# First loop of a two-block transformer kernel: the second attention's weights folded by head pair, from 64 rows per head, with VW transposed by DMA and one power for two layer norms

## The chip, the core and the metric

The kernel runs on one core of a Trainium2 chip. The metric is the device time of one execution in microseconds. TensorE, VectorE, ScalarE and GpSimd (POOL in the profile) each take their instructions in order; SyncE (SP) issues most of the DMAs. Engines wait for one another only through semaphores.

## What is computed

`x` is 4 batches of 1024 tokens of 256 values (32 tiles of 128 tokens), `ctx` 4 batches of 77 keys (L = 77). Weights are plain matrices; all of it is float32.

```python
x = x + attention0(layernorm(x), ctx)      # one head, hidden 256, key mask
x = x + ffn0(layernorm(x))                 # token shift, sigmoid gate, squared relu
x = x + attention1(layernorm(x), ctx)      # 16 heads of 64, additive mask
x = x + ffn1(layernorm(x))                 # 8-bit fake-quantised, gated silu, 704 hidden
# attention1, for head h of batch b:
#   scores = x Wq[:, h] (ctx[b] Wk[:, h])^T / 8;  out += softmax(scores) (ctx[b] Wv[:, h]) Wo[h, :]
```

## The kernel before

Attention1 is run on folded weights. For each batch and head, G = Wq[:, h] (ctx Wk[:, h])^T / 8 (256 x 77) gives the scores straight from the normalised x, and VW = (ctx Wv[:, h]) Wo[h, :] (77 x 256) gives the output straight from the probabilities. Both are kept as a pair of float16 tensors, a high and a low part (`G1`, `VW1`). VW has the keys of all 16 heads (1232) on the partitions, in ten chunks of 128, so that 77 keys of a head cross chunk borders.

There are four stages: a prologue (transposes and folded weights of attention0), the first loop (attention0 and ffn0 over the 32 tiles, and beside it the folding of G and VW), attention1 over the tiles, and ffn1 for all tiles.

The first loop is a software pipeline of steps `s`. In one step the attention of tile `s` (condition `att`), the token mixing of tile `s - 1` (`mix`), the ffn of tile `s - 2` (`ffn`) and the first layer norm of tile `s + 1` (`ln1`) are in work, together with one head pair `pp` of one batch `pb` of the weight folding: 8 pairs x 4 batches = 32 units. The order within a step is written out by hand, one function `step` per engine; steps 3 to 26 are in a hardware loop of eight steps per turn, the others are written out. On each engine:

- TensorE (L1416): transposes of xn1; K and V of the pair (four matmuls of 77 columns); scores; k and r of the ffn; transposes of xn2; G (two of 154 columns, against `KTz`, which holds the two heads' keys with zeros in the other head's rows); VW (two or three of 256 columns, with `VTz` slid along the partitions); transpose of the probabilities; value matmuls of the ffn; attention output.
- ScalarE: xT1 copy (L738), relu (L743), exp (L747), tanh (L752), xT2 copy (L757), G high part (L766), VW high part (L772), probabilities' copy (L777).
- VectorE: K and V placed with their zeros (L1073, L1077), score plus bias (L1087), LN2 normalise (L1057), LN1 statistics (L1042), maximum (L1097), LN1 aggregate and eps (L1047, L1053), reciprocal (L1104), G low part (L1111), LN1 normalise (L1057), mixing in four pieces (L1123), x after attention (L1129), VW low part (L1135), LN2 statistics (L1042), y2 (L1146), LN2 aggregate and eps.
- GpSimd: column carried over (L585), square (L593), power of LN1 (L570), difference dx of the token shift (L601), power of LN2 (L570), x after the ffn (L608). In step 2 the maxima of the weights are shared first (`partition_all_reduce`, L577), from which VectorE finds the scales and the additive mask (`find_scales`, `make_mask`).
- SP: after all pairs are done, loads of the ffn1 weights (L489 on), then the transposes of the next stage: x (L514), and the probabilities' high and low part (L503, L508).

A layer norm goes over two engines: VectorE adds eps to the variance (`add_eps`), and GpSimd raises the sum to -1/2 (`rstd`).

## Time and profile before

| | us |
|---|---|
| median of 3 runs (lowest, highest) | 649.98 (647.2, 650.73) |
| the profiled execution | 648.28 |
| its span, first to last instruction | 646.4 |
| busy in the span: TensorE, VectorE, ScalarE, GpSimd | 546.6, 499.3, 377.9, 371.8 |

The first loop lies between about 30 and 286 us, attention1 between about 286 and 546, ffn1 after it. The profile names an instruction by its line, writes PE for a matmul, PEld for a weight load, DVE for VectorE, ACT for ScalarE, POOL for GpSimd, and SPq for what SP issues. A float32 matmul is recorded as two passes. `[idle before <-releaser]` behind a row says how long the engine had idled and what ended it.

### The profile page before, as it was taken

How to read it: one execution, taken by the hardware profiler on the slowest of the kernel's cores; microseconds unless marked ns; L12 is line 12 of the kernel's file. 1: busy time of each engine (PE TensorE's matmuls, PEld its weight loads, DVE VectorE, ACT ScalarE, POOL GpSimd, SP SyncE). 2: the span in 40 equal slices, each digit the busy share in tenths (PEclk: the TensorE clock that was granted, in tenths of full speed). 3: DMA queues.
4: the chain of work that ended last, by engine and by line, in shares of the span. 5: the costliest groups of instructions: out<-in, count | busy, mean ns of one | idle time of the engine just before them, and what ended most of it. 6: DMA issues, size and time to landing. Idle time of an engine off the chain costs nothing.

```text
span 646.4 us, 12308 instructions
## 1 busy us (share of the span) xinstructions
PE 546.6 (85%) x3492; PEld 400.5 (62%) x3492; DVE 499.3 (77%) x1414; ACT 377.9 (58%) x992; POOL 371.8 (58%) x528
## 2 busy tenths in 40 slices
PE   3864999999999999957997899999999985689386
PEld 2643878787878778843665566767667664233164
DVE  3585887888778888846897888988989883599566
ACT  1211334333433334336798888987988873599792
POOL 2011444334443444334887899998998984499530
PEclk9956999999999999988999999999999998699789
DMA  8910000000000000041558896565675663333198
GB/s 277 348 40 0 3 1 2 0 0 0 0 0 0 0 0 2 2 134 25 108 99 137 149 167 114 113 99 99 123 116 105 100 109 63 83 82 82 36 339 276
DMA packets 134474, 55.47 MB, mean 86 GB/s; under 512 B 117214, under 2 KB 130069, under 8 KB 134421
## 3 DMA queue, kind: packets, MB, share of 16 engines
q1 hardware_dynamic: 129573, 45.36, 33.4%
q0 software_dynamic: 3744, 9.31, 4.2%
q8 instruction: 23, 0.38, 0.2%
q10 hardware_dynamic: 1104, 0.17, 0.2%
q14 instruction: 30, 0.25, 0.1%
HBM read 12.88 MB, written 4.19 MB: 26 GB/s over the span
## 4 chain that ended last, share of the span: by engine, by line
issue 26%; POOL 19%; PE 17%; DVE 15%; DMA 12%; ACT 8%; SPq 1%; DVEq 1%; POOLq 1%; ACTq 0%
PE bank L1374 16%; DMA work<-work 11%; POOL work L634 7%; DVE small L1042 3%; POOL small L570 3%; POOL work L601 3%; POOL work L625 2%; POOL small L651 2%; ACT work L901 2%; ACT work L757 1%; DVE small L1312 1%; DVE work L1057 1%; DVE work L1233 1%; DMA arena<-in_L_xattn_Wo 1%; DVE small L1201 1%
## 5 line engine op out<-in xcount | busy, mean ns | idle before, releaser
L1374 PE MATMUL bank<-arena,work 128*128 128x256 f16 (+2 forms) x1536 | 225.9, 299 | 30.2 <-DMA work<-work 30.0
L1374 PEld LDWEIGHTS bank<-arena,work 128*128 128x128 f16 x1536 | 148.7, 98 | 93.5 <-DMA work<-work 20.6
L1374 PE MATMUL bank<-work 128*128 128x256 f32 (+5 forms) x704 | 136.1, 338 | 11.4 <-POOL work L593 8.5
L570 POOL TENSOR_TENSOR small<-small 128x1 f32<-128x1 f32 x64 | 35.1, 549 | 157.6 <-DVE small L1053 157.6
L1374 PEld LDWEIGHTS bank<-work 128*128 128x128 f32 (+1 forms) x704 | 100.0, 197 | 28.6 <-issue 9.8
L634 POOL TENSOR_TENSOR work<-work 128x770 f16<-128x770 f32 x64 | 85.4, 1356 | 0.6 <-ACT work L828 0.6
L625 POOL TENSOR_TENSOR work<-work,small 128x770 f32<-128x770 f32 x64 | 79.9, 1268 | 2.7
L1201 DVE TENSOR_REDUCE small<-bank 128x5 f32<-128x385 f32 (+1 forms) x96 | 55.0, 573 | 16.8 <-PE bank L1374 16.7
L811 ACT ACTIVATE work<-bank,small 128x77 f32<-128x77 f32 x160 | 64.1, 414 | 1.1
L1042 DVE BATCH_NORM_STATS2 small<-x_sb 128x6 f32<-128x256 f32 (+1 forms) x128 | 51.0, 416 | 1.4 <-ACT arena L717 0.4
L743 ACT ACTIVATE work<-bank 128x256 f32<-128x256 f32 x32 | 12.3, 384 | 63.1 <-PE bank L1374 63.1
L1374 PE MATMUL bank<-work,arena 128*128 128x154 f32 (+3 forms) x272 | 47.8, 302 | 0.6 <-ACT work L717 0.6
L820 ACT ACTIVATE work<-work,small 128x385 f32<-128x385 f32 x64 | 41.6, 649 | 11.4 <-DVE work L1211 11.0
L828 ACT ACTIVATE work<-work 128x770 f16<-128x770 f32 x64 | 45.9, 717 | 2.7 <-POOL work L625 2.6
L1211 DVE TENSOR_TENSOR work<-bank,small 128x385 f32<-128x385 f32 x64 | 38.4, 600 | 6.8 <-DVE small L1201 0.5
L651 POOL TENSOR_TENSOR small<-small 128x2 f32<-128x2 f32 (+1 forms) x37 | 24.9, 673 | 30.3 <-DVE small L1258 20.4
L1374 PEld LDWEIGHTS bank<-work,arena 128*128 128x128 f32 x272 | 40.4, 201 | 2.9 <-issue 1.2
L1111 DVE SCALAR_TENSOR_TENSOR arena<-bank,small,arena 128x308 f32 (+1 forms) x32 | 17.2, 539 | 31.7 <-ACT arena L766 31.7
L1219 DVE TENSOR_REDUCE small<-work 128x5 f32<-128x385 f32 x64 | 37.7, 590 | 2.4 <-ACT work L820 2.2
L1057 DVE TENSOR_SCALAR work<-x_sb,small 128x256 f32 (+1 forms) x64 | 32.9, 514 | 5.7 <-POOL small L570 2.1
L738 ACT ACTIVATE work<-bank 128x256 f32<-128x256 f32 x32 | 12.3, 385 | 42.3 <-PE bank L1426 42.3
L1123 DVE SCALAR_TENSOR_TENSOR work<-work,small 128x128 f32<-128x128 f32 x128 | 36.3, 348 | 0.0
(166 smaller groups left out, 1061.8 us busy)
## 6 DMA issues: line engine op xcount, KB each, us to landing
work<-work POOLq DMA_DIRECT2D x16, 384.0 KB, 4.6
x_sb<-in_x SPq DMA_DIRECT2D x4, 1024.0 KB, 12.0
out_x<-x_sb SPq DMA_DIRECT2D x8, 512.0 KB, 5.4
work<-work POOLq DMA_DIRECT2D x7, 256.0 KB, 2.3
work<-work SPq DMA_TRANSPOSE x104, 3.4
xn<-xn POOLq DMA_DIRECT2D x3, 384.0 KB, 3.3
arena<-in_L_xattn_Wk SPq DMA_DIRECT2D x1, 1024.0 KB, 9.4
arena<-in_L_xattn_Wq SPq DMA_DIRECT2D x1, 1024.0 KB, 11.0
```

Of the source, the lines that this page charges most:

```text
L570: nc.gpsimd.tensor_tensor(rs, ve, neghalf, ALU.pow).then_inc(n[tag + "_rstd"], 1)
L625: nc.gpsimd.tensor_tensor(part, part, rec3s[:, h0:h0 + nh].unsqueeze(2).to_broadcast([P, nh, L]), ALU.mult).then_inc(n["probs3_ready"], 1)
L634: nc.gpsimd.tensor_tensor(P16[i % 2][:, 1, cols_], es[i % 2][:, cols_], P16[i % 2][:, 0, cols_], ALU.subtract).then_inc(n["P16_ready"], 1)
L651: nc.gpsimd.tensor_tensor(rs34[:, ln], ve34[:, ln], neghalf.to_broadcast([P, ln.stop - ln.start]), ALU.pow)\
L811: last = nc.scalar.activation(es[s % 2][:, h * L:(h + 1) * L], banks[3 * (s % 2)][:, h * L:(h + 1) * L], ACT.Exp, scale=unscale[:, 0:1], b ...
L820: nc.scalar.activation(part, part, ACT.Exp, scale=unscale[:, 0:1]).then_inc(n["exp3_done"], 1)
L828: nc.scalar.activation(P16[i % 2][:, 0, cols_], es[i % 2][:, cols_], ACT.Copy).then_inc(n["P16_high"], 1)
L1042: v.bn_stats(st, tile(i)).then_inc(n[tag + "_stats"], 1)
L1057: v.tensor_scalar(dst, tile(i), mv[:, 0:1], rs, ALU.subtract, ALU.mult).then_inc(n[ready], 1)
L1201: v.tensor_reduce(mx3[:, h0:h0 + nh] if q else nmx, banks[3 * (s % 2) + q][:, 0:nh * L] .rearrange("p (h k) -> p h k", h=nh), AX.X, ALU.ma ...
L1211: v.tensor_tensor(es[s % 2][:, h0 * L:(h0 + nh) * L].rearrange("p (h k) -> p h k", h=nh), banks[3 * (s % 2) + q][:, 0:nh * L].rearrange("p ...
L1374: return nc.tensor.matmul(o_, l, r, start=start, stop=stop)
```

## The change

The folding is done for all four batches at once and in other units. A unit `u` folds, for one head pair, either G or VW^T for one half (128) of the 256 channels: two matmuls of 308 columns (4 x 77), one per head, each from the 64 rows of its head in the weight and in K or V, into a bank of its own. K and V of a pair (`K1`, `V1`) come from two matmuls of 308 columns each in two of four steps, and a ScalarE copy puts them in place; `KTz`, `VTz` and `halves` are gone. G's results are in their final layout. VW comes out transposed (channels on the partitions); its high and low parts go to a ring of four chunks (`stage`), cut at chunk borders (`key_pieces`), and SP transposes each chunk into `VW1` by DMA, two DMAs per chunk, 20 in all.

Both layer norms of a step now share one eps sum and one power. LN1's statistics run two tiles ahead. The x after the ffn is added a step later. The steps are all written out, with no hardware loop. In attention1 only waits for VW's arrival are added (before the first output, and at two later places on ScalarE and VectorE). The diff, cut:

```diff
+    def key_pieces(h):
+        k0, k1 = h * L, (h + 1) * L
+        return [(j, max(k0, j * P) - j * P, min(k1, (j + 1) * P) - j * P, max(k0, j * P) - k0, min(k1, (j + 1) * P) - k0)
+    def last_head(j):
+        return min((j * P + P - 1) // L, H - 1)
...
-        VW1 = [w.rearrange("p (b j n) -> p b j n", b=B, j=NJ) for w in pair(B * NJ * D)]
+        VW1 = [w.rearrange("p (j b n) -> p j b n", b=B, j=NJ) for w in pair(B * NJ * D)]
...
-        VTz = spare[:, o:o + NP * SLOT].rearrange("p (q k) -> p q k", q=NP)
-        o += NP * SLOT
+        stage = spare[:, o:o + RING * B * NC * P].bitcast(F16)\
+            .rearrange("p (s l b c k) -> p s l b c k", s=RING, l=2, b=B, c=NC)
+        o += RING * B * NC * P
...
+        def steps1(step):
+            for s in range(-2, NT + 3):
+                step(s)
...
+        U_LAST = 4 * NP
+        def kv_of(u):
+            if 0 <= u < U_LAST and u % 4 < 2:
+                return "KV"[u % 4], u // 4
...
+        def fold_of(u):
+            if not 1 <= u <= U_LAST:
+                return None, 0, 0
+            return (("W", u // 4 - 1, 1), ("G", u // 4, 0), ("G", u // 4, 1), ("W", u // 4, 0))[u % 4]
...
+            def transpose_vw(j):
+                h = last_head(j)
+                sp.wait_ge(n1["fold_low"], 2 * (4 * (h // 2 + 1) - 1) + h % 2 + 1)
+                for l in range(2):
+                    sp.dma_start_transpose(VW1[l][:, j, :, :].rearrange("p b n -> p (b n)").rearrange("p (g n) -> p g n", n=P),
+                                           stage[:, j % RING, l, :, :, :].rearrange("p b c k -> p (b c k)"))\
+                        .then_inc(vw_landed(j)[0], 16)
+            LAST_PAIR = [j for j in range(NJ) if last_head(j) // 2 == NP - 1]
+            for j in range(LAST_PAIR[0]):
+                transpose_vw(j)
+            sp.wait_ge(n1["kv_done"], ALL_KV)
+            sp.wait_ge(n1["fold_done"], LAST_G)
...
+            for j in LAST_PAIR:
+                transpose_vw(j)
...
-                if isinstance(s, int) and s == 2:
+                if s == 2:
 
                     pool.wait_ge(n0["bounds_found"], 6)
                     nc.gpsimd.partition_all_reduce(boundsa, bounds, P, RMAX).then_inc(n0["bounds_shared"], 1)
-                if mix:
+                ln = slice(0 if is_tile(s + 1) else 1, 2 if is_tile(j) else 1)
+                if ln.start < ln.stop:
+                    pool.wait_ge(n["ln12_var_eps"], s + 2)
+                    wait(pool, n["xn1_ready"], min(s + 1, NT))
+                    wait(pool, n["xn2_ready"], j)
+                    nc.gpsimd.tensor_tensor(rs12[:, ln], ve12[:, ln], neghalf.to_broadcast([P, ln.stop - ln.start]), ALU.pow)\
+                        .then_inc(n["ln12_rstd"], 1)
+                if is_tile(m - 1):
+                    pool.wait_ge(n["y2_ready"], m)
+                    nc.gpsimd.tensor_tensor(tile(m - 1), tile(m - 1), y2, ALU.add).then_inc(n["x_after_ffn0"], 1)
...
-                if ln1:
-                    rstd(n, "ln1", s + 1, ve1, rs1)
...
-                if att:
-                    rstd(n, "ln2", s, ve2, rs2)
...
+                kind, p = kv_of(u)
+                if kind:
+                    act.wait_ge(n["kv_done"], kv_count(u))
+                    wait(act, n["fold_done"], 4 * p - 2 if kind == "K" else 4 * p)
+                    nc.scalar.activation(K1 if kind == "K" else V1, banks[7][:, 0:BL], ACT.Copy,
+                                         scale=float(DH) ** -0.5 if kind == "K" else 1.0).then_inc(n["kv_placed"], 1)
+                if is_tile(s):
+                    act.wait_ge(n["max0_ready"], s + 1)
+                    nc.scalar.activation(t0e, t0, ACT.Exp, bias=nmax0, accum_out=sum0).then_inc(n["probs0_ready"], 1)
...
-                if att:
-                    act.wait_ge(n["max0_ready"], s + 1)
-                    nc.scalar.activation(t0e, t0, ACT.Exp, bias=nmax0, accum_out=sum0).then_inc(n["probs0_ready"], 1)
...
+                if is_tile(s):
+                    act.wait_ge(n["probs0_transposed"], s + 1)
+                    nc.scalar.activation(eT0[0:L, :], banks[4][0:L, 0:P], ACT.Copy).then_inc(n["eT0_ready"], 1)
...
-                    act.wait_ge(n["g_pair_done"], m + 1)
...
-                    act.wait_ge(n["vw_done"], m + 1)
...
+                kind, p, c = fold_of(u)
+                if kind:
+                    act.wait_ge(n["fold_done"], folds(u))
+                    for e in range(2):
+                        h = 2 * p + e
+                        bank = banks[5 + e][:, 0:BL].rearrange("p (b k) -> p b k", b=B)
+                        if kind == "G":
+                            last = nc.scalar.activation(G1[0][:, :, c, h * L:(h + 1) * L], bank, ACT.Copy, scale=scales[:, 0:1])
+                        else:
+                            for cj, a0, a1, b0, b1 in key_pieces(h):
+                                if cj >= RING:
+                                    act.wait_ge(*vw_landed(cj - RING))
+                                last = nc.scalar.activation(stage[:, cj % RING, 0, :, c, a0:a1], bank[:, :, b0:b1], ACT.Copy,
+                                                            scale=scales[:, 1:2])
+                        last.then_inc(n["fold_high"], 1)
...
+                def low_parts(u):
+                    kind, p, c = fold_of(u)
+                    for e in range(2 if kind else 0):
+                        h = 2 * p + e
+                        dve.wait_ge(n["fold_high"], 2 * (folds(u) - 1) + e + 1)
+                        bank = banks[5 + e][:, 0:BL].rearrange("p (b k) -> p b k", b=B)
+                        if kind == "G":
+                            at_ = (slice(None), slice(None), c, slice(h * L, (h + 1) * L))
+                            last = v.scalar_tensor_tensor(G1[1][at_], bank, scales[:, 0:1], G1[0][at_], ALU.mult, ALU.subtract)
+                        else:
+                            for cj, a0, a1, b0, b1 in key_pieces(h):
+                                last = v.scalar_tensor_tensor(stage[:, cj % RING, 1, :, c, a0:a1], bank[:, :, b0:b1],
+                                                              scales[:, 1:2], stage[:, cj % RING, 0, :, c, a0:a1],
+                                                              ALU.mult, ALU.subtract)
+                        last.then_inc(n["fold_low"], 1)
+                if is_tile(j) or is_tile(s + 1):
+                    dve.wait_ge(n["ln12_rstd"], s + 2)
+                if is_tile(j):
+                    wait(dve, n["xn2_transposed"], j)
+                    normalise(n, "ln2", j, mv2, rs12[:, 1:2], xn2, "xn2_ready")
+                if is_tile(s + 1):
+                    wait(dve, n["xn1_transposed"], s + 1)
+                    normalise(n, "ln1", s + 1, mv1, rs12[:, 0:1], xn1, "xn1_ready")
+                low_parts(s - 2)
+                if is_tile(s):
                     dve.wait_ge(n["scores0_done"], s + 1)
                     v.tensor_tensor(t0, banks[0][:, 0:L], bias0[:, batch(s), :], ALU.add).then_inc(n["scores0_biased"], 1)
-                if ln1:
-                    stats(n, "ln1", s + 1, st1)
-                if att:
                     dve.wait_ge(n["scores0_biased"], s + 1)
                     v.tensor_reduce(nmax0, t0, AX.X, ALU.max, negate=True).then_inc(n["max0_ready"], 1)
-                if ln1:
-                    moments(n, "ln1", s + 1, st1, mv1)
-                    add_eps(n, "ln1", s + 1, mv1, ve1)
...
+                if is_tile(s):
                     dve.wait_ge(n["probs0_ready"], s + 1)
                     v.reciprocal(rec0, sum0).then_inc(n["rec0_ready"], 1)
-                if ffn:
-                    dve.wait_ge(n["g_high_placed"], m + 1)
...
-                if ln1:
-                    wait(dve, n["xn1_transposed"], s + 1)
-                    normalise(n, "ln1", s + 1, mv1, rs1, xn1, "xn1_ready")
+                prepare(s, "pieces")
+                if is_tile(j):
...
-                if ffn:
-                    dve.wait_ge(n["vw_high_placed"], m + 1)
...
+                if is_tile(s + 2):
+                    stats(n, "ln1", s + 2, st1)
+                if is_tile(s):
                     dve.wait_ge(n["x_after_attn0"], s + 1)
                     apart(dve)
                     stats(n, "ln2", s, st2)
-                if ffn:
+                if is_tile(s + 2):
+                    moments(n, "ln1", s + 2, st1, mv1)
+                if is_tile(s):
+                    moments(n, "ln2", s, st2, mv2)
+                if is_tile(s) or is_tile(s + 2):
+                    wait(dve, n["ln1_moments"], min(s + 3, NT))
+                    wait(dve, n["ln2_moments"], s + 1)
+                    ln = slice(0 if is_tile(s + 2) else 1, 2 if is_tile(s) else 1)
+                    v.tensor_scalar(ve12[:, ln], mv12[:, 1::2][:, ln], EPS, None, ALU.add).then_inc(n["ln12_var_eps"], 1)
...
-                    wait(pe, n["kv_pair_placed"], m)
-                    for w, o_ in ((Wk1s, 0), (Wv1s, L)):
...
+                kind, p = kv_of(u)
+                if kind:
+                    wait(pe, n["kv_placed"], kv_count(u) - 1)
+                    w = Wk1s if kind == "K" else Wv1s
+                    for c in range(NC):
+                        last = mm(banks[7][:, 0:BL], w[:, c, p * P:(p + 1) * P], cT[:, c, :], c == 0, c == NC - 1)
+                    last.then_inc(n["kv_done"], 1)
...
-                if ffn:
...
-                    wait(pe, n["vw_placed"], m)
-                    for e, jj in enumerate(chunks_after(pp)):
...
+                if is_tile(s):
                     pe.wait_ge(n["probs0_ready"], s + 1)
                     wait(pe, n["x_after_attn0"], s)
                     nc.tensor.transpose(banks[4][0:L, 0:P], t0e, ident[:, :]).then_inc(n["probs0_transposed"], 1)
-                if ffn:
+                kind, p, c = fold_of(u)
+                if kind:
+                    wait(pe, n["fold_low"], 2 * (folds(u) - 1))
+                    pe.wait_ge(n["kv_placed"], 2 * p + 1 if kind == "G" else 2 * p + 2)
+                    w, keys = (WqT1, K1) if kind == "G" else (Wo1s, V1)
+                    for e in range(2):
+                        rows = slice(e * DH, (e + 1) * DH)
+                        last = mm(banks[5 + e][:, 0:BL], w[rows, p, c * P:(c + 1) * P], keys[rows, :], True, True)
+                    last.then_inc(n["fold_done"], 1)
```

The order of a step on VectorE. Before, in a step that stands written out, from score plus bias to x after attention (`bank` is PSUM, `arena` holds G1 and VW1, `small` the per-token columns):

```order
L1087 TENSOR_TENSOR work<-bank,work 128x77 [waits scores0_done]
L1057 TENSOR_SCALAR work<-x_sb,small 128x256 [waits ln2_rstd,xn2_transposed]
L1042 BN_STATS small<-x_sb 128x6 [waits x_rest_loaded]
L1097 TENSOR_REDUCE small<-work 128x1 [waits scores0_biased]
L1047 BN_AGGR small<-small 128x2 [waits ln1_stats]
L1053 TENSOR_SCALAR small<-small 128x1 [waits ln1_rstd,ln1_moments]
L1104 RECIPROCAL small<-small 128x1 [waits probs0_ready]
L1111 SCALAR_TENSOR_TENSOR arena<-bank,small,arena 128x2x154 [waits g_high_placed]
L1057 TENSOR_SCALAR work<-x_sb,small 128x256 [waits ln1_rstd,xn1_transposed]
L1123 SCALAR_TENSOR_TENSOR work<-work,small 128x128 [waits r_done,shift_diff]
L1123 SCALAR_TENSOR_TENSOR work<-work,small 128x128 x3
L1129 SCALAR_TENSOR_TENSOR x_sb<-bank,small,x_sb 128x256 [waits rec0_ready,attn0_done]
```

Now, in a step with a G unit, from the eps sum to x after attention (L1172 is eps, L1177 y2; L1097 normalises LN2, then LN1; L1114 is the G low part):

```order
L1172 TENSOR_SCALAR small<-small 128x2 [waits ln2_moments,ln1_moments]
L1177 SCALAR_TENSOR_TENSOR work<-work,bank 128x256 [waits x_after_ffn0,v_done,tanh_ready]
L1097 TENSOR_SCALAR work<-x_sb,small 128x256 [waits xn2_transposed,ln12_rstd]
L1097 TENSOR_SCALAR work<-x_sb,small 128x256 [waits xn1_transposed]
L1114 SCALAR_TENSOR_TENSOR arena<-bank,small,arena 128x4x77 [waits fold_high] x2
L1133 TENSOR_TENSOR work<-bank,work 128x77 [waits scores0_done]
L1135 TENSOR_REDUCE small<-work 128x1 [waits scores0_biased]
L1139 RECIPROCAL small<-small 128x1 [waits probs0_ready]
L1147 SCALAR_TENSOR_TENSOR work<-work,small 128x128 [waits r_done,shift_diff]
L1147 SCALAR_TENSOR_TENSOR work<-work,small 128x128 x3
L1153 SCALAR_TENSOR_TENSOR x_sb<-bank,small,x_sb 128x256 [waits rec0_ready,attn0_done]
```

LN1's normalise (L1057 at the end of the first list) and the low parts (L1111) stood between the reciprocal and mixing; now they stand ahead of the score. LN1's statistics, aggregate and eps are gone from here; they stand behind x after attention.

The order of a step on ScalarE, before (first) and now (second, a step with a K or V copy, L787, and a G unit, L822):

```order
L738 ACTIVATE work<-bank 128x256 [waits xn1_transposed]
L743 ACTIVATE work<-bank 128x256 [waits k_squared,k_done]
L747 ACTIVATE work,small<-work,small 128x77 [waits max0_ready]
L752 ACTIVATE work<-bank 128x256 [waits y2_ready,r_done]
L757 ACTIVATE work<-bank 128x2x128 [waits xT2_carried,xn2_transposed]
L766 ACTIVATE arena<-bank,small 128x2x154 [waits g_pair_done]
L772 ACTIVATE arena<-bank,small 128x256 [waits vw_done]
L777 ACTIVATE work<-bank 77x128 [waits probs0_transposed]
```

```order
L780 ACTIVATE work<-bank 128x256 [waits xn1_transposed]
L787 ACTIVATE work<-bank 128x308 [waits fold_done,kv_done]
L792 ACTIVATE work,small<-work,small 128x77 [waits max0_ready]
L796 ACTIVATE work<-bank 128x256 [waits k_squared,k_done]
L801 ACTIVATE work<-bank 128x256 [waits y2_ready,r_done]
L806 ACTIVATE work<-bank 128x2x128 [waits xT2_carried,xn2_transposed]
L810 ACTIVATE work<-bank 77x128 [waits probs0_transposed]
L822 ACTIVATE arena<-bank,small 128x4x77 [waits fold_done]
L822 ACTIVATE arena<-bank,small 128x4x77
```

The relu (L743, now L796) has gone from ahead of exp (L747, L792) to behind it; the probabilities' copy (L777, L810) from behind the high parts to ahead of them.

The end of the loop on SP, now (`xn` holds the ring, L559 is the x transpose of attention1):

```order
L488 DMA arena<-in_L_ffn_w_gate 128x5x256 [waits fold_done,kv_done]
L488 DMA arena<-in_L_ffn_w_gate 64x256
L488 DMA arena<-in_L_ffn_w_up 128x5x256
L488 DMA arena<-in_L_ffn_w_up 64x256
L488 DMA arena<-in_L_ffn_w_down 128x2x704
L523 DMA_TRANSPOSE arena<-xn 128x8x128 [waits fold_low]
L523 DMA_TRANSPOSE arena<-xn 128x8x128
L523 DMA_TRANSPOSE arena<-xn 128x8x128 [waits fold_low]
L523 DMA_TRANSPOSE arena<-xn 128x8x128
L559 DMA_TRANSPOSE work<-work 128x4x128 [waits x16_ready] x2
```

Ahead of the x transpose stood only the five loads of the ffn1 weights (L488, once L457); now four transposes of VW stand between them, and the loads wait for the unit before the last two.

## Rows read from the trace of the kernel before

**Rows 1.** Windows view, first loop from the second to the last mixing; busy us, clock, DMA.

```profile
61.82:278.24 216.42, 205.13 (x1292) 171.99 (x1291) 174.00 (x621) 84.36 (x266) 90.66 (x178) 0.99 0.00 1
```

**Rows 2.** Waits view, eight steps (75.86 to 133.99 us): total us, times, longest.

```profile
POOL small L570 <- DVE small L1053: 32.5, 16, 4.1
```

**Rows 3.** Timeline, one step of the first loop: start us, us, engine, line, operation.

```profile
244.04 1.14 DVE L1123 SCALAR_TENSOR_TENSOR work<-work,small 128x128 f32<-128x128 f32 x4
...
245.09 0.48 DVE L1129 SCALAR_TENSOR_TENSOR x_sb<-bank,small,x_sb 128x256 f32<-128x256 f32 x1
...
245.49 0.48 DVE L1135 SCALAR_TENSOR_TENSOR arena<-bank,small,arena 128x256 f16<-128x256 f32 x1
...
245.88 0.42 DVE L1042 BATCH_NORM_STATS2 small<-x_sb 128x6 f32<-128x256 f32 x1
246.21 0.41 DVE L1146 SCALAR_TENSOR_TENSOR work<-work,bank 128x256 f32<-128x256 f32 x1
246.53 0.18 DVE L1047 BATCH_NORM_AGGREGATE small<-small 128x2 f32<-128x6 f32 x1
246.74 0.15 DVE L1053 TENSOR_SCALAR small<-small 128x1 f32<-128x1 f32 x1
...
246.98 0.55 POOL L570 TENSOR_TENSOR small<-small 128x1 f32<-128x1 f32 x1 [3.32 <-DVE small L1053]
...
247.26 0.23 DVE L1087 TENSOR_TENSOR work<-bank,work 128x77 f32<-128x77 f32 x1
...
247.63 0.64 DVE L1057 TENSOR_SCALAR work<-x_sb,small 128x256 f32<-128x256 f32 x1
...
248.20 0.41 DVE L1042 BATCH_NORM_STATS2 small<-x_sb 128x6 f32<-128x256 f32 x1
...
248.53 0.21 DVE L1097 TENSOR_REDUCE small<-work 128x1 f32<-128x77 f32 x1
...
248.78 0.36 ACT L747 ACTIVATE work<-work,small 128x77 f32<-128x77 f32 x1 [1.27 <-DVE small L1097]
...
249.14 0.39 ACT L752 ACTIVATE work<-bank 128x256 f32<-128x256 f32 x1
...
249.42 0.38 ACT L757 ACTIVATE work<-bank 128x256 f32<-128x256 f32 x1
...
249.94 0.61 POOL L601 TENSOR_TENSOR work<-work 128x256 f32<-128x256 f32 x1 [0.17 <-ACT work L757]
...
250.24 0.54 DVE L1111 SCALAR_TENSOR_TENSOR arena<-bank,small,arena 128x308 f16<-128x308 f32 x1 [0.81 <-ACT arena L766]
...
250.69 0.41 DVE L1057 TENSOR_SCALAR work<-x_sb,small 128x256 f32<-128x256 f32 x1
...
251.01 1.13 DVE L1123 SCALAR_TENSOR_TENSOR work<-work,small 128x128 f32<-128x128 f32 x4
```

**Rows 4.** Groups by shape, GpSimd, next stage: busy, mean ns, idle before.

```profile
L651 POOL TENSOR_TENSOR small<-small 128x2 f32<-128x2 f32 x27 | 19.3, 716 | 15.7 <-DVE small L1258 15.7
```

**Rows 5.** Timeline, same step, TensorE: value and attention matmuls.

```profile
250.11 1.48 PE L1374 MATMUL bank<-work 128*128 128x256 f32 x6
```

**Rows 6.** Timeline, VectorE, prologue: a unit of two matmuls of 308 columns.

```profile
22.44 0.48 DVE L937 TENSOR_TENSOR arena<-bank,arena 128x308 f32<-128x308 f32 x1 [0.56 <-PE bank L1374]
```

**Rows 7.** Timeline, start of the first loop: last bound search and all-reduce.

```profile
40.98 2.28 DVE L951 TENSOR_REDUCE small<-xn 128x1 f32<-128x2048 f32 x1
...
52.58 0.39 POOL L577 PARTITION_ALL_REDUCE small<-small  x1 [5.79 <-issue]
```

**Rows 8.** Timeline, end of the first loop, and SP's transposes of line 503.

```profile
284.81 0.41 DVE L1146 SCALAR_TENSOR_TENSOR work<-work,bank 128x256 f32<-128x256 f32 x1
...
289.57 1.30 SPq L514 DMA_TRANSPOSE work<-work  x1
...
L503 SPq DMA_TRANSPOSE work<-work x32: 1260/1336/2066, 306.0 to 535.8; - x32
```

**Rows 9.** Windows view, four us of the scale and mask chains.

```profile
56.00:60.00 4.00, 0.00 (x0) 0.00 (x0) 3.09 (x8) 0.90 (x3) 0.01 (x1) 0.50 0.00 0
```

241 lines of the change are left out of this document (79 added, 162 removed).

## The prediction

> **What bounds the kernel now.** I read the stage first (which engine is busy in the first loop), then who waits for whom, then one step in order of time. In the first loop TensorE is busy 205.13 of 216.42 us at a granted clock of 0.99, VectorE 174.00, ScalarE 84.36, GpSimd 90.66 [rows 1]. By share TensorE looks like the bound. The longest wait says otherwise: GpSimd waits for VectorE's `eps` sum 32.5 us in eight steps, up to 4.1 us each time [rows 2]. That wait is the place where the step's work goes round one ring. Follow it in the step from 244.04 to 251.01, a written-out one [rows 3]: mixing (L1123), x after attention (L1129), V low part (L1135), LN2 statistics, y2 (L1146), aggregate, eps, then GpSimd's power, back to VectorE to normalise LN2 (L1057), LN1 statistics, the score maximum (L1097), over to ScalarE for exp, tanh and the copy of xT2 (L757), GpSimd's difference dx (L601), G low part (L1111), LN1 normalise (L1057), and mixing again. The ring closes in 251.01 - 244.04 = 6.97 us, and no TensorE instruction ends a piece of it. VectorE takes its instructions in order, so every one that stands between two links of the ring is part of it, and every one that fills the time of a wait elsewhere is free.
>
> **What the change does to this ring.** It takes work from TensorE, which is not the limit, and some from VectorE; but it also changes the order on VectorE and ScalarE. I lay the new ring with the start-to-start distances of rows 3.
> - Mixing to x after attention 1.05; x after attention to the next 0.40; two statistics 0.33 each (245.88 to 246.21); two aggregates 0.18 and 0.21; eps to power 0.24. Together 2.74. Now it is 246.98 - 244.04 = 2.94: the V low part (0.39) and y2 (0.32) leave this part, LN1's statistics and aggregate (0.33 and 0.18) come in.
> - Power to LN2 normalise: 0.65 now with a power of 0.55. The new power has two columns where both layers are due; the later stage's power of that shape takes 0.716 [rows 4], so 0.65 + 0.17 = 0.82.
> - LN2 normalise to the next 0.57; LN1 normalise 0.32; two low parts of 308 elements at 0.45 each (250.24 to 250.69) 0.90; score plus bias 0.23; maximum to exp 0.25. Together 2.27 from LN2 normalise to exp, where it is 248.78 - 247.63 = 1.15 today. **This is the main loss, 1.12 us.** Both low parts and the LN1 normalise now stand ahead of the maximum; today they stand behind it, in time in which VectorE waits for ScalarE anyway (it idles 0.81 us ahead of the G low part).
> - exp 0.36, then relu, which stood ahead of exp in the shade and is now behind it, 0.28 (the distance of two such copies, 249.14 to 249.42), tanh 0.28, xT2 copy to dx 0.52, dx 0.61 and 0.10 for the hand-over (power to VectorE: 0.65 less 0.55). Together 2.15; today exp to mixing is 2.23, since the G low part and LN1 normalise still stand ahead of mixing.
> - Sum: 2.74 + 0.82 + 2.27 + 2.15 = 7.98 us for a step with a G fold. A step with a VW fold has on average 25/8 instead of 2 low parts per head pair, since keys cross chunk borders; the 1.1 extra ones are small, 0.15 each like the eps sum, so 8.15. Half the steps are of each kind: **8.07**.
> - The reverse of it: whatever TensorE saves (the four matmuls of 77 columns, two of 154 and two or three of 256 give way to two of 308 and, in half the steps, two more) is off this ring. But a second path now starts at exp: exp 0.46 to its ready signal, transpose of the probabilities some 0.25, the fold, the value matmuls and the attention matmul 1.48 (six passes, [rows 5]), 0.10 to VectorE. The fold has two matmuls of 308 columns. In the prologue a unit of two such takes 0.48 + 0.56 = 1.04 [rows 6]. So this path has 3.33 from exp to x after attention, against 0.36 + 0.28 + 0.28 + 0.52 + 0.71 + 1.05 = 3.20 on the ring: 0.13 more, step 8.20. No row shows matmuls of 64 rows each on different halves of the array; their cost is between one matmul (0.52) and two (1.04), and anything below 0.91 is free. I take **8.15**, nearest the only row but with some of that chance in it.
> - The Trainium skill, TensorE: Matmul & The Clock Gate, Part 3 on packing small matmuls, states that matmuls whose operands lie on different row groups run concurrently; by it the fold would cost less than 0.91, the step 8.07, and the total 2 us less. No row here shows it.
>
> **The sum.** The window of rows 1 runs from the second mixing (61.82) to the last (278.24): 30 intervals of 7.21 us. The last y2 starts at 284.81 [rows 8], so the stretch takes 222.99 us now, with a tail of 6.57. 28 full steps at 8.15 make 228.2. The last two intervals and the tail I put at 7.4, 5.8 and 5.0 (18.2, bounds 17 and 20): they have no further tile to normalise, then none to attend to, and y2 no longer stands behind V's low part. So 246.4: **+23.4**.
> Start: the last bound search ends at 43.26 (40.98 + 2.28), but the all-reduce stands behind the power of that step, has 5.79 us of issue from 46.79 on, and ends at 52.97 [rows 7]; the scale and mask chains follow it, then mixing at 61.82 waits also for G parts and a power. In the new order the all-reduce stands ahead of the power and can start at 43.3, and ScalarE's wait for the scales comes behind the probabilities' copy. I take **-4** (bounds -5.5 and 0: the power of that step now stands behind the all-reduce).
> End: SP now has four transposes of VW's last two chunks ahead of the first x transpose of the next stage. One transpose of 1280 columns costs SP 1.34 us [rows 8]; four of 1024 cost about 4.3 us of SP. They are released about 1 us after the last y2, so SP is free at about +5.3, and the x transpose is wanted at 289.57 - 284.81 = +4.76. With the queue's transfers behind each other I take **+2.5** (bounds 0 and 5). The FFN weights, issued in that place until now, go about two steps earlier, into an idle queue; VW's other 16 transposes lie under the loop. The first attention of the next stage waits for all of VW later than for its scores, so that wait costs nothing.
> Also at nothing: the dropped memset of VTz (GpSimd idle in the prologue) and the loop registers. The later stages keep their code.
> Total +21.9 on the profiled execution's 648.28 (span 646.4): 670.2. The median of the runs is 1.7 higher, so **671 us**.
>
> **Rivals.**
> - *Faster: TensorE is the bound after all.* It is busy 95% of the loop [rows 1]. If its order, not VectorE's, set the step, the step would lose about 0.8 us of TensorE work (at 0.49 for 256 columns [rows 5], two of 154 and two of 256 make 1.6 and the four short ones some 0.8; against them one and a half pairs of 1.04): 28 x 0.8 = 22 less, -4 at the start, +2.5 at the end: 626 us. It decides if VectorE's ring can close in under 6.5 us, that is if 1.5 of the 7.98 above were not serial. Against it: TensorE's ends are modelled, and the ring of rows 3 has no TensorE link. Chance 0.06.
> - *No change:* the low parts and LN1 normalise run in the time of another wait after all (the ring is then 8.07 - 1.2 = 6.9, and start, end and steps cancel to within 3 us of now). It would need VectorE to have idle time before the maximum, which the in-order queue gives it only while it waits for the power. 650 us, chance 0.05.
> - *A drain.* The Trainium skill, TensorEngine Tiling (Array Packing), Key Properties, says that changing the tiling mode drains TensorE. As a mechanism here: twice per step, ahead of and behind the fold, priced at one pass of 0.25 each (1.48 over six, [rows 5]). The second path becomes 3.83, the step 8.70, the total +15: 687 us. Without a row for or against, chance 0.06.
> - *The clock.* TensorE would be busy some 5.7 us of 8.15, with a pause of about 2 us between LN2's transposes and exp. At a granted clock of 0.99 nothing is lost; in 56 to 60 us, with no matmul at all, the clock is 0.50, the lower level of 1.2 GHz [rows 9]. If it fell in each step, the second path would gain 2.5 us a step: 28 x 2.5 = 70, 741 us. A pause of 2 us is shorter than that one. Chance 0.04.
> - *The change doesn't do what it says*, the two halves being run one after the other, moves nothing but the step from 8.07 to 8.20: inside the forecast.
>
> **How the numbers follow.** The forecast has 0.79: slower by 21 us. Its own bounds: the step from 7.85 (the power as short as now, and free folds) to 8.5 (0.35 more for hand-overs that no row shows) make -8 and +10, and start, tail and end together -6 and +5: 657 to 686. The range is the same; outside it are the faster, the unchanged and the clock case and a part of the drain. Faster by over 0.5% (what a measurement of this kernel can tell from no change) 0.06, the same 0.05, slower 0.89 (the forecast, the drain and the clock).
>
> **What would show it.** In the changed profile: mixing to mixing 8.0 to 8.3 us in the loop; VectorE idle about 2 us between the reciprocal and mixing, and under 0.2 between LN1 normalise and the maximum; TensorE's busy share down to about 70%; a power of 0.71; the second mixing at about 58; the first x transpose of the next stage behind four VW transposes. A step below 7.2 us would make the ring argument wrong; a granted clock below 0.95 in the loop would point to the clock.

## The result and the profile after

The changed kernel takes 696.65 us (median of 4 runs, 694.15 to 703.29) against 649.39 us (647.2 to 650.73) on the same chip: ratio 1.0747, 95% interval 1.0661 to 1.0833. It is slower, as forecast, but by 47 us where 21 were forecast, and almost 11 us above the top of the range. The profiled execution has a span of 692.8 us, 46.4 more than before's 646.4.

The windows view of the changed kernel, as [rows 1]: the loop from the second to the last mixing, one step with TensorE at nearly full clock, two steps with a low clock, and one of the same kind as those two at the full clock.
```profile
core 0: us, PE busy (x) PEld busy (x) DVE busy (x) ACT busy (x) POOL busy (x), PEclk, DMA share, GB/s
63.21:326.21 263.00, 212.65 (x972) 153.85 (x972) 169.56 (x548) 89.41 (x296) 83.47 (x150) 0.86 0.12 23
158.63:166.90 8.27, 6.45 (x36) 4.73 (x35) 5.72 (x20) 3.30 (x13) 2.81 (x5) 0.98 0.21 40
132.44:141.39 8.95, 8.47 (x33) 6.43 (x32) 5.69 (x19) 2.73 (x11) 2.81 (x5) 0.62 0.25 31
166.90:176.15 9.25, 8.46 (x33) 6.40 (x33) 5.68 (x18) 2.72 (x11) 2.81 (x5) 0.65 0.12 22
141.39:149.53 8.14, 5.91 (x33) 4.07 (x32) 5.59 (x18) 2.72 (x11) 2.81 (x5) 1.00 0.01 2
```
The same 30 intervals take 263.00 us where they took 216.42: all of the loss is in this loop. The granted clock is 0.86, where it was 0.99. VectorE is busy for less time than before. Of the 28 full steps nine last 8.14 to 8.27, as the ring says, and two 8.40 and 8.44; seventeen last 8.67 to 10.29, and sixteen of these seventeen have a granted clock of 0.62 to 0.86. In the two long steps shown it is 0.62 and 0.65, so TensorE runs most of them at the lower level, 1.2 GHz, and the same 33 matmul records keep it busy for 8.47 us instead of 5.91 in the step from 141.39 (the step from 158.63 has a K or V product more).

One step at the full clock, in order of time (as [rows 3]). It is the new ring:
```profile
158.63 1.14 DVE L1147 SCALAR_TENSOR_TENSOR work<-work,small 128x128 f32<-128x128 f32 x4 [1.41 <-POOL work L649]
159.68 0.48 DVE L1153 SCALAR_TENSOR_TENSOR x_sb<-bank,small,x_sb 128x256 f32<-128x256 f32 x1
...
161.51 0.70 POOL L622 TENSOR_TENSOR small<-small 128x2 f32<-128x2 f32 x1 [2.92 <-DVE small L1172]
162.18 0.72 POOL L627 TENSOR_TENSOR x_sb<-x_sb,work 128x256 f32<-128x256 f32 x1
162.25 1.13 DVE L1097 TENSOR_SCALAR work<-x_sb,small 128x256 f32<-128x256 f32 x2 [0.42 <-POOL small L622]
...
163.11 0.44 PE L1487 MATMUL bank<-ident,work 128*128 128x128 f32 x2
163.30 1.10 DVE L1117 SCALAR_TENSOR_TENSOR xn<-bank,small,xn 128x304 f16<-128x304 f32 x3
...
164.58 0.23 DVE L1135 TENSOR_REDUCE small<-work 128x1 f32<-128x77 f32 x1
164.84 0.36 ACT L792 ACTIVATE work<-work,small 128x77 f32<-128x77 f32 x1 [3.50 <-DVE small L1135]
...
165.35 0.34 PE L1492 MATMUL bank<-ident,work 128*77 128x128 f32 x1 [1.80 <-ACT work L792]
...
165.61 0.79 PE L1401 MATMUL bank<-work,arena 64*128 64x308 f32 x4
...
166.25 0.61 POOL L649 TENSOR_TENSOR work<-work 128x256 f32<-128x256 f32 x1
...
166.90 0.35 DVE L1147 SCALAR_TENSOR_TENSOR work<-work,small 128x128 f32<-128x128 f32 x1 [1.41 <-POOL work L649]
```
Mixing to power 2.88 (forecast 2.74), power to LN2 normalise 0.74 (0.82), normalise to exp 2.59 (2.27 + 0.15), exp to mixing 2.06 (2.15): 8.27, forecast 8.15 for a VW step. VectorE idles 1.41 ahead of mixing and 0.52 ahead of the reciprocal, and not at all between LN1 normalise and the maximum. TensorE idles 1.80 ahead of the transpose of the probabilities.

The same view of a step in which the clock was low. Here TensorE comes in:
```profile
132.44 1.14 DVE L1147 SCALAR_TENSOR_TENSOR work<-work,small 128x128 f32<-128x128 f32 x4 [1.41 <-POOL work L649]
134.04 0.64 PE L1450 MATMUL bank<-ident,work 128*128 128x128 f32 x2
134.29 0.48 DVE L1153 SCALAR_TENSOR_TENSOR x_sb<-bank,small,x_sb 128x256 f32<-128x256 f32 x1 [0.70 <-PE bank L1401]
...
135.15 4.46 PE L1401 MATMUL bank<-work 128*128 128x77 f32 x16 [0.47 <-ACT work L780]
...
139.44 0.38 PE L1487 MATMUL bank<-ident,work 128*128 128x128 f32 x2
```
The scores, k and r matmuls take 4.46 us (2.37 in the step above, 2.77 in the one from 141.39), LN2's transposes start 7.00 us behind mixing (4.48 in both), and VectorE's x after attention, which had followed mixing without a gap, waits 0.70 for the attention matmul. The step is 0.8 longer than the one from 141.39.

This is not the longest kind. The steps of 9.9 to 10.3 us have a higher mean clock, 0.83 to 0.84, but in them the low clock falls on the value and attention matmuls (1.56 us ahead of the step from 158.63), for which VectorE waits. From the step at 256.35:
```profile
256.15 2.84 PE L1401 MATMUL bank<-work 128*128 128x256 f32 x6
...
256.35 1.14 DVE L1147 SCALAR_TENSOR_TENSOR work<-work,small 128x128 f32<-128x128 f32 x4 [1.41 <-POOL work L649]
...
259.03 0.48 DVE L1153 SCALAR_TENSOR_TENSOR x_sb<-bank,small,x_sb 128x256 f32<-128x256 f32 x1 [1.54 <-PE bank L1401]
```
So what a low stretch costs depends on what stands in it: against the same steps of run fill2 below, the sixteen are 0.6 to 1.6 us longer.

The start, on GpSimd (as [rows 7]):
```profile
47.57 0.39 POOL L615 PARTITION_ALL_REDUCE small<-small  x1 [5.79 <-issue]
54.97 0.73 POOL L622 TENSOR_TENSOR small<-small 128x2 f32<-128x2 f32 x1 [7.00 <-issue]
```
The all-reduce is 5 us earlier, but the power behind it has 7.00 us of issue ahead of it. VectorE (10.49 us) and TensorE (10.54 us) wait for that power. The second mixing comes at 63.21, where it was 61.82. In the trace of before the same wait stood ahead of the next operation of this kind, mostly in the shade of the scale and mask chains (VectorE waited only 1.00 us for GpSimd behind it):
```profile
59.99 0.60 POOL L593 TENSOR_TENSOR work<-work 128x256 f32<-128x256 f32 x1 [6.88 <-issue]
```
The hand-over to the next stage, from the last y2 to the first scores (as [rows 8]):
```profile
331.31 0.42 DVE L1177 SCALAR_TENSOR_TENSOR work<-work,bank 128x256 f32<-128x256 f32 x1 [2.47 <-PE bank L1401]
...
332.34 5.38 SPq L523 DMA_TRANSPOSE arena<-xn  x4
...
337.76 7.29 SPq L559 DMA_TRANSPOSE work<-work  x2
...
340.49 1.77 PE L1401 MATMUL bank<-arena,work 128*128 128x385 f16 x5 [9.28 <-DMA work<-work]
```
9.18 us, where it was 7.44 (284.81 to 292.25).

### The profile page after: what moved, and what is told of

It is laid out like the page before. It is cut to its first block, busy times and chain, and to the rows that moved or that the text cites. A ratio compares the mean times of both kernels' runs of the same rounds, so it can differ in the third digit from the quotient of the medians.

```text
span 692.8 us, 11106 instructions
## 1 busy us (share of the span) xinstructions
PE 552.2 (80%) x3164; PEld 380.5 (55%) x3164; DVE 490.6 (71%) x1334; ACT 382.9 (55%) x1026; POOL 361.7 (52%) x497
## 4 chain that ended last, share of the span: by engine, by line
DVE 30%; POOL 20%; PE 19%; issue 13%; DMA 9%; ACT 7%; SPq 1%; DVEq 0%; POOLq 0%; ACTq 0%
PE bank L1401 17%; DMA work<-work 8%; POOL work L676 7%; DVE work L1097 5%; POOL small L622 3%; POOL work L667 3%; DVE xn L1117 2%; DVE small L1339 2%; DVE arena L1114 2%; DVE small L1089 2%; POOL small L693 2%; DVE x_sb L1153 2%; DVE small L1094 2%; DVE work L1147 2%; ACT work L954 2%
## 5 line engine op out<-in xcount | busy, mean ns | idle before, releaser
L1401 PE MATMUL bank<-work 128*128 128x256 f32 (+3 forms) x704 | 159.6, 381 | 12.3 <-ACT work L780 10.0
L1401 PEld LDWEIGHTS bank<-work 128*128 128x128 f32 (+1 forms) x704 | 119.9, 222 | 46.4 <-ACT work L780 14.9
L622 POOL TENSOR_TENSOR small<-small 128x2 f32<-128x2 f32 (+1 forms) x34 | 23.3, 685 | 152.1 <-DVE small L1172 145.1
L792 ACT ACTIVATE work<-work,small 128x77 f32<-128x77 f32 x32 | 11.5, 360 | 125.5 <-DVE small L1135 125.5
L643 POOL TENSOR_TENSOR work<-work 128x256 f32<-128x256 f32 x32 | 19.6, 612 | 74.6 <-ACT work L796 74.6
L1097 DVE TENSOR_SCALAR work<-x_sb,small 128x256 f32<-128x256 f32 x64 | 35.6, 593 | 24.5 <-POOL small L622 24.5
L1089 DVE BATCH_NORM_STATS2 small<-x_sb 128x6 f32<-128x256 f32 x128 | 48.3, 415 | 1.4 <-ACT arena L759 0.4
L1492 PE MATMUL bank<-ident,work 128*77 128x128 f32 x32 | 11.2, 349 | 42.2 <-ACT work L792 42.1
L693 POOL TENSOR_TENSOR small<-small 128x2 f32<-128x2 f32 (+1 forms) x37 | 24.9, 673 | 30.0 <-DVE small L1285 16.5
L780 ACT ACTIVATE work<-bank 128x256 f32<-128x256 f32 x32 | 12.3, 383 | 45.3 <-PE bank L1450 45.3
L1401 PE MATMUL bank<-work,wgT 128*128 128x512 bf16 x96 | 30.2, 398 | 6.5 <-DMA work<-work 6.5
```

The costliest lines, as they stand in the source:

```text
L622: nc.gpsimd.tensor_tensor(rs12[:, ln], ve12[:, ln], neghalf.to_broadcast([P, ln.stop - ln.start]), ALU.pow)\
L693: nc.gpsimd.tensor_tensor(rs34[:, ln], ve34[:, ln], neghalf.to_broadcast([P, ln.stop - ln.start]), ALU.pow)\
L1089: v.bn_stats(st, tile(i)).then_inc(n[tag + "_stats"], 1)
L1097: v.tensor_scalar(dst, tile(i), mv[:, 0:1], rs, ALU.subtract, ALU.mult).then_inc(n[ready], 1)
L1401: return nc.tensor.matmul(o_, l, r, start=start, stop=stop)
```

## The experiments

Theory A: the ring sets the step at 8.15 us, and most of the rest of the loss is the clock, which falls because TensorE now stands idle for more of a longer step. Theory B: the long steps have another cause and the clock only goes with them. Theory C: TensorE or its order is the bound. All runs (ratio to the kernel before with its 95% interval; loop is from the second to the last mixing, clock is the granted clock in it):

| run | us | ratio | loop us | clock |
|---|---|---|---|---|
| before | 649.4 | 1 | 216.4 | 0.99 |
| the change | 696.7 | 1.075 (1.066 to 1.083) | 263.0 | 0.86 |
| fill4 | 679.0 | 1.046 (1.043 to 1.048) | 244.4 | 1.00 |
| fill2 | 676.8 | 1.043 (1.040 to 1.046) | 244.5 | 0.99 |
| fold_first | 691.5 | 1.066 (1.061 to 1.071) | 258.4 | 0.86 |
| b_less | 644.9 | 0.993 (0.991 to 0.996) | 214.3 | 0.99 |
| b_less2 | 646.7 | 0.996 (0.994 to 0.999) | 215.2 | 0.98 |
| order | 645.4 | 0.995 (0.992 to 0.998) | 213.1 | 0.99 |
| o_pow | 645.4 | 0.994 (0.991 to 0.996) | 214.5 | 0.99 |
| o_xf | 642.3 | 0.992 (0.989 to 0.994) | 210.5 | 0.98 |
| o_2pow | 630.8 | 0.973 (0.971 to 0.975) | 199.1 | 0.98 |
| fill2_2pow | 679.5 | 1.050 (1.044 to 1.056) | 245.5 | 0.99 |
| relu | 720.3 | 1.103 (1.096 to 1.109) | 290.2 | 0.83 |
| relu_fill2 | 693.9 | 1.068 (1.062 to 1.073) | 262.6 | 0.94 |
| best1 | 633.1 | 0.974 (0.971 to 0.977) | 200.7 | 0.98 |
| best2 | 630.9 | 0.972 (0.968 to 0.975) | 198.6 | 0.99 |
| best3 | 634.1 | 0.978 (0.975 to 0.981) | 199.3 | 0.98 |

### The clock: fill4, fill2, fold_first

```diff
+                if is_tile(s) and is_tile(j):
+                    wait(pe, n["kv_placed"], kv_count(min(max(u, 0), U_LAST - 1)))
+                    for f in range(4):          # fill2: range(2)
+                        mm(banks[7][:, BL:512], ident[:, :], WrT[...][:, 0:512 - BL], True, True)
                 if is_tile(s):
                     pe.wait_ge(n["probs0_ready"], s + 1)
```


> The changed kernel plus four matmuls of 128x204 (fp32, constants as operands, into the unused columns of bank 7, read by nobody) on TensorE in every step of the first loop, ahead of the wait for exp, where it idles 1.2 to 1.9 us. At the full clock they last about 1.4 us in all. Theory A (the clock falls because TensorE pauses; that and not the ring is the missing 20 us): granted clock at least 0.97 from the second to the last mixing, all full steps 8.0 to 8.4, loop about 243 in place of 263, time 675 (670 to 682). Theory B (the long steps come from something else, the lower clock only goes with them): more TensorE work can only lengthen, 696 to 706, and steps of 8.7 to 9.9 stay. Theory C (the changed kernel is now bound by TensorE): 1.4 x 30 = 42 us more.

> As fill4, with two of the extra matmuls in place of four (some 0.7 us of TensorE work in a step at the full clock). fill4 gave 30 steps of 8.14 to 8.66 at a granted clock of 1.00 and 679.0 us. If the clock depends on how much TensorE stands still: between the changed kernel and fill4, clock 0.9 to 1.0, some long steps left, 680 to 690. If only the one long pause ahead of exp mattered and it is now short enough: as fill4, 679. If fill4's gain was an accident of where its matmuls stand: 696 or more.

The windows view of fill2, second to last mixing, and TensorE ahead of the transpose of the probabilities in one step:
```profile
64.92:309.44 244.52, 203.42 (x1088) 148.83 (x1088) 168.02 (x548) 89.60 (x296) 83.61 (x150) 0.99 0.12 24
```
```profile
160.04 0.86 PE L1401 MATMUL bank<-work,ident 128*128 128x204 f32 x4
162.00 0.33 PE L1496 MATMUL bank<-ident,work 128*77 128x128 f32 x1 [1.11 <-ACT work L792]
```
With useless work added on TensorE both kernels are faster, by 17.7 and 19.9 us. In fill2 24 of the 28 full steps last 8.15 to 8.32, four 8.40 to 8.66; all the longer ones are gone. So A holds, and the clock's share of the loop is 263.0 - 244.5 = 18.5 us. B and C would have it longer. Twice the dose gives no more.

fold_first adds nothing; it takes the fold out of the path behind exp and puts it ahead of the transpose:
```diff
+                (the fold's block)
                 if is_tile(s):
                     pe.wait_ge(n["probs0_ready"], s + 1)
                     ...
-                (the fold's block)
```


> The changed kernel with one piece of its order on TensorE put back: the fold's two (or four) matmuls stand ahead of the transpose of the probabilities, where the folds stood before the change. Not one matmul more or less; the pause ahead of exp is some 0.8 us shorter, and the path from exp to the attention matmul too. If it is the long pause in each step that lets the clock fall (fill2 and fill4 filled it with idle work and had 0.99 to 1.00): granted clock 0.97 or more in the loop, full steps 8.1 to 8.3, 674 to 680. If the clock needs more work, not a shorter pause: as the changed kernel, 0.86, but a shorter path in the steps with the low clock, 685 to 697. If the folds now wait for VectorE's low parts, the transpose comes late and steps are over 8.5 at the full clock too.

```profile
62.83:321.25 258.42, 213.24 (x972) 153.33 (x972) 169.40 (x547) 86.61 (x296) 83.47 (x150) 0.86 0.12 24
```
```profile
163.80 0.79 PE L1401 MATMUL bank<-work,arena 64*128 64x308 f32 x4 [0.90 <-DVE xn L1117]
164.69 0.33 PE L1502 MATMUL bank<-ident,work 128*77 128x128 f32 x1
165.66 2.51 PE L1401 MATMUL bank<-work 128*128 128x256 f32 x6 [0.63 <-POOL work L643]
```
The pause of 1.80 is now two, of 0.90 and 0.63, with the same work, and the clock is 0.86 as in the changed kernel; fill2 leaves a pause of 1.11 in one piece, with more work, and has 0.99. So it was not the length of the longest pause that decided. What goes with the clock in these runs is all of TensorE's idle time in a step, its pauses taken together: 1.53 us in this step of fold_first and 1.80 in the change, 1.11 in fill2, and 0.66 in order below, with the change's own work in a shorter step and a clock of 0.99. No run separates the sum of the pauses from their places. The 5 us that fold_first gains come with a shorter path behind exp; the two intervals overlap, and that this path is their cause was only argued. The Trainium skill, TensorE: Matmul & The Clock Gate, Part 1, says that a monitor sets the clock by how busy TensorE has been lately; by that rule added work raises it, and fill2 against the change (0.99 against 0.86) agrees.

### Is TensorE the bound? b_less, b_less2

Both are edits of the kernel before, on TensorE alone. b_less computes 16 columns of each G and VW product; b_less2 in addition leaves out most of these products and most of the keys' and values'. From b_less:
```diff
-                            last = mm(banks[7][:, e * D:(e + 1) * D], VTz[:, q, a:a + P], Wo1s[:, q, :],
+                            last = mm(banks[7][:, e * D:e * D + 16], VTz[:, q, a:a + P], Wo1s[:, q, 0:16],
```


> The kernel before the change with less TensorE work and everything else as it was: the matmuls of the G fold and of the VW fold are cut to 16 columns each (so the folded weights are mostly left out). TensorE's work falls by 1.3 to 1.6 us of a 7.2 us step, to about 75% busy, as in the changed kernel. Clock theory: the granted clock in the loop falls from 0.99 to 0.8 to 0.9 and the kernel with less work is slower, 655 to 675. Ring theory alone: VectorE's ring does not see it, 645 to 650. TensorE bound: 28 x 1.4 = 39 us faster, 610.

> The kernel before the change, with nearly all of the weight folding left out on TensorE alone: one matmul of 16 columns where it had two each for the first products of keys and values, two for G, two to five for VW; ScalarE, VectorE and GpSimd do all they did. Of TensorE's 6.8 us a step some 2.6 us go. The first such kernel (folds cut in columns, not in number) kept TensorE 197 of 214 us busy and its clock at 0.99, and was 4.5 us faster. Clock theory: at about 4.3 us of work in 7.1 the granted clock falls below 0.95 in the loop and steps become longer than 7.2, 655 to 700, with less work. Ring theory alone: steps of 7.1, as before, 640 to 646. TensorE bound: 28 x 2.6 us less, 577.

The windows view of b_less2, second to last mixing:
```profile
64.34:279.57 215.23, 186.53 (x1063) 143.05 (x1061) 173.36 (x620) 81.22 (x266) 90.69 (x178) 0.98 0.00 1
```
Most steps keep their 7.1 us; only the six of 7.62 and 7.70 fall, to 7.38 and 7.45, in both runs, perhaps because a longer VW product stood in a path there (not shown). C falls: with 18.6 us less of TensorE's busy time (205.13 to 186.53) the loop gains 1.2. My expectation that the clock would fall here as well was wrong. It stayed at 0.98: the short matmuls keep TensorE busy longer than their columns say (a product of 16 columns, two passes, 0.29 us), so it is still busy 6.09 us of a step of 7.11, where I had expected 4.3. These two runs settle whether TensorE is the bound. They are no test of the clock, since the idle time stayed at 1 us a step or less; that less work brings the clock down is shown by no run on its own.

### The order on VectorE: order

```diff
-                if is_tile(s + 1):
-                    ...
-                    normalise(n, "ln1", s + 1, mv1, rs12[:, 0:1], xn1, "xn1_ready")
-                low_parts(s - 2)
                 if is_tile(s):
                     ...
                     v.tensor_reduce(nmax0, t0, AX.X, ALU.max, negate=True)...
                 ...
+                low_parts(s - 2)
+                if is_tile(s + 1):
+                    ...
+                    normalise(n, "ln1", s + 1, mv1, rs12[:, 0:1], xn1, "xn1_ready")
                 if is_tile(s):
                     dve.wait_ge(n["probs0_ready"], s + 1)
```


> The changed kernel with one move on VectorE: the two low parts and the LN1 normalise stand behind the score maximum, in the time in which VectorE waits for exp, shift_diff and tanh. The ring theory: 0.9 to 1.2 for the low parts and 0.32 leave the path from LN2 normalise to exp, part of it comes back ahead of mixing; full steps about 6.9, loop 263 - 30 x 1.2 (8.15 to 6.9) = 225 with the low clock's steps kept, and, since TensorE is then busy 90% of the step, with the clock back at 0.97 or more about 208 to 212. Time 642 to 652 with the clock back, 660 without. If the ring theory is wrong (TensorE or hand-overs bound), the move gives under 5 us: 692 or more.

645.4 us, in the range of theory A. Most steps last 7.06 to 7.19 (I expected 6.9), 1.1 us less than the change's at the full clock, and the clock is back at 0.99 by itself: the ring's part and the clock's part of the loss come back with one move.

### The power and a shared resource: o_2pow, o_xf, fill2_2pow

o_2pow undoes one part of the change, on the kernel of order. The diff is cut: each power has a semaphore of its own, and each normalise waits for its own.
```diff
-                    nc.gpsimd.tensor_tensor(rs12[:, ln], ve12[:, ln], neghalf.to_broadcast(...), ALU.pow)
+                    nc.gpsimd.tensor_tensor(rs12[:, 1:2], ve12[:, 1:2], neghalf, ALU.pow)   (LN2)
+                    nc.gpsimd.tensor_tensor(rs12[:, 0:1], ve12[:, 0:1], neghalf, ALU.pow)   (LN1)
```


> The kernel of run order with one part of the change undone: two one-column powers, LN2's first, LN1's behind it, in place of the two-column one. Ring theory: LN2's normalise comes 0.70 - 0.55 = 0.15 us earlier in each step, LN1's power is in the shade of it: steps 6.9 to 7.05 in place of 7.06 to 7.19, 28 x 0.15 = 4.2: 641. If one power was worth having (GpSimd's queue decides, next power later): 645 to 648.

14.6 us in place of 4.2. The timelines say where. In order, GpSimd's add of y2 (L627) starts together with LN2's normalise:
```profile
139.73 0.70 POOL L622 TENSOR_TENSOR small<-small 128x2 f32<-128x2 f32 x1 [3.04 <-DVE small L1172]
140.40 0.73 POOL L627 TENSOR_TENSOR x_sb<-x_sb,work 128x256 f32<-128x256 f32 x1
140.47 0.81 DVE L1097 TENSOR_SCALAR work<-x_sb,small 128x256 f32<-128x256 f32 x1 [0.42 <-POOL small L622]
```
In o_2pow the second, small power stands between them, and the add falls beside VectorE's t0 and low parts, which read a PSUM bank and are as long as ever:
```profile
141.41 0.55 POOL L623 TENSOR_TENSOR small<-small 128x1 f32<-128x1 f32 x1 [3.17 <-DVE small L1174]
141.92 0.55 POOL L625 TENSOR_TENSOR small<-small 128x1 f32<-128x1 f32 x1
141.99 0.41 DVE L1099 TENSOR_SCALAR work<-x_sb,small 128x256 f32<-128x256 f32 x1 [0.27 <-POOL small L623]
...
142.44 0.73 POOL L629 TENSOR_TENSOR x_sb<-x_sb,work 128x256 f32<-128x256 f32 x1
...
142.74 1.10 DVE L1119 SCALAR_TENSOR_TENSOR xn<-bank,small,xn 128x304 f16<-128x304 f32 x3
```
0.81 becomes 0.41, and the power is 0.15 shorter: together 0.55 a step, of which 0.5 show (steps 6.52 to 6.64). Was it the power or the add? o_xf keeps the one power and moves the add behind dx, to the end of GpSimd's step; fill2_2pow splits the power in the change's own order, where LN1's normalise follows LN2's at once.

> The kernel of run order, with its one two-column power, and GpSimd's add of y2 to x moved from right behind the power to the end of GpSimd's step, behind dx. Sharing theory (VectorE's LN2 normalise takes 0.81 us beside that add, 0.41 alone): LN2's normalise at 0.41, steps 0.3 to 0.4 shorter, 6.7 to 6.85, about 634 to 637, without touching the power. If the two-column power itself was the 0.5 us of run o_2pow: 644 to 647.

> Run fill2 (clock held by two extra matmuls) with two one-column powers in place of the one of two columns, in the change's own order on VectorE. In run o_2pow the same edit gave 14.6 us in place of the 4.2 expected; its trace has LN2's normalise at 0.41 us beside GpSimd's second power, where run order has 0.81 beside GpSimd's add of y2 (L627). Sharing theory (VectorE's normalise is slow beside a 256-element GpSimd operation): here LN1's normalise follows at once and takes the slow stretch instead, so only 0.15 of the power is gained: steps 8.0 to 8.1 in place of 8.15 to 8.28, 672 to 674. If the two-column power itself costs more than its 0.15: 0.5 a step, 662.

Of o_xf:
```profile
138.40 0.41 DVE L1097 TENSOR_SCALAR work<-x_sb,small 128x256 f32<-128x256 f32 x1 [0.42 <-POOL small L622]
...
141.26 0.72 POOL L650 TENSOR_TENSOR x_sb<-x_sb,work 128x256 f32<-128x256 f32 x1
141.34 1.58 DVE L1147 SCALAR_TENSOR_TENSOR work<-work,small 128x128 f32<-128x128 f32 x4 [0.43 <-POOL work L645]
```
The normalise is at 0.41 with the two-column power untouched, so its 0.40 came from the add; only the other 0.15 is the power's. But the add now stands beside mixing, which takes 1.58 instead of 1.14: the 0.4 has moved, not gone, and the run gains 3 us where I expected 9 to 11. fill2_2pow shows the same from the other side: LN2's and LN1's normalise take 1.33 together there, 1.13 in the change, since the second is held, and steps are 8.20 against 8.15 (679.5 us; I expected 672 to 674). The Trainium skill, SBUF — State Buffer, Who interferes with whom, says that VectorE and GpSimd contend for one port pair when a VectorE instruction has two SBUF inputs or is of a two-port mode, as some tensor_scalar forms are, and not when it has at most one SBUF input outside those modes. Mixing and the normalise against the low parts agree. The page also says that the later one blocks fully. Here it starts 0.07 and 0.08 behind the add and lasts 0.40 and 0.44 longer, while the add has some 0.65 left: less than a full block, and the measurement decides.

### Relu ahead of exp: relu, relu_fill2

```diff
-                (exp)
                 nc.scalar.activation(kr, banks[1][:, 0:D], ACT.Relu).then_inc(n["relu_ready"], 1)
+                (exp)
```


> The changed kernel with one move on ScalarE: relu stands ahead of exp again, as before the change. Ring theory: its 0.28 leaves exp to tanh, step 7.9 in place of 8.15, 28 x 0.25 = 7 us: 690. Clock theory: the pause of TensorE ahead of exp stays, so steps with a low clock stay; 686 to 692. If neither: 696.

> Run relu (relu ahead of exp, 720.3 us, clock 0.83, steps up to 10.5) with the two extra matmuls of fill2. If relu lost only by the clock: clock 0.98 or more, steps 7.87 to 8.0 as its one warm step, 30 x 0.28 = 8 us under fill2: 666 to 671. If relu ahead of exp is bad by itself (exp waits for the k matmuls): over 677.

Run relu missed everything I had expected of it: 720.3 us (clock 0.83). With the clock at 0.94, relu_fill2 still takes 693.9, so relu ahead of exp is bad by itself, though not for the reason I gave. Most steps at the full clock last 8.57 to 8.70, not 7.87. From relu_fill2:
```profile
157.40 1.57 DVE L1097 TENSOR_SCALAR work<-x_sb,small 128x256 f32<-128x256 f32 x2 [0.42 <-POOL small L622]
...
158.00 0.25 POOL L635 COPY work<-work 128x2 f32<-128x2 f32 x1
158.21 0.61 POOL L643 TENSOR_TENSOR work<-work 128x256 f32<-128x256 f32 x1
```
Relu ahead of exp lets GpSimd's square of relu (L643) start 0.8 us behind the start of the normalises in place of 3.4 (162.25 to 165.64 in the change), beside the pair of normalises, which takes 1.57 instead of 1.13. The one step of 7.87 in run relu was one in which that square came behind the pair (69.73 against 69.74). So the ring lost 0.44 to the sharing for the 0.28 it won, and 0.25 more because x after attention now waits for TensorE (mixing to x after attention 1.31 in place of 1.05). That the longer step is also why the clock fell further in run relu was only argued.

### The start, and the kernels that came of it: o_pow, best1, best2, best3

o_pow is order with the power of the third step ahead of the all-reduce.

> The kernel of run order with the power of the third step ahead of the all-reduce on GpSimd. In run order the all-reduce has 5.58 us of issue ahead of it, the power behind it 7.35 more, and VectorE and TensorE stand still for it. Now the power runs first, normalise, bias and maximum go under the all-reduce, and the second wait of about 7 falls on k2. Second mixing at about 62.5 to 63.5 in place of 65.7, the rest as it was: 642.5. If the wait of about 7 does not follow the all-reduce but the power itself (a table or code that pow needs): it stands ahead of the power as before or comes twice, 645 or more.

```profile
46.05 0.70 POOL L618 TENSOR_TENSOR small<-small 128x2 f32<-128x2 f32 x1 [3.86 <-DVE small L1172]
52.57 0.39 POOL L623 PARTITION_ALL_REDUCE small<-small  x1 [5.82 <-issue]
52.85 0.25 POOL L635 COPY work<-work 128x2 f32<-128x2 f32 x1
60.36 0.60 POOL L643 TENSOR_TENSOR work<-work 128x256 f32<-128x256 f32 x1 [7.26 <-issue]
```
The wait of 7 does follow the all-reduce, not the power: it now falls on k2. First to second mixing is 18.45 us in place of 20.55, but the next step takes 8.31 instead of 6.93, and the time is the same, 645.4.

> Order, two powers and the powers ahead of the all-reduce together. o_2pow had 630.8; in o_pow the second mixing came at 61.63 where order had 65.71 and, with the same first mixing, about 2.5 us of that are the edit's. Expected 628 to 629 (steps 6.52 to 6.64 unchanged, second mixing at 61.5 to 62.5). If the start is tied to something else (DMA landing, the mask chain): 631.

> best1 with relu ahead of exp on ScalarE. In run relu this move made the kernel slower by 24 us at a low clock (steps of 10.3 us, clock 0.83), though its warm steps were 7.87 in place of 8.14. Ring theory with the clock held (0.98 in o_2pow, pauses under 0.5 us): k2 and dx come up to 0.36 earlier, until TensorE's path from exp to the attention matmul limits: 0.05 to 0.25 a step, 622 to 627. If exp now waits for relu and k, as it did in the low-clock steps of run relu: 631 or more.

> Order, two powers, relu ahead of exp, and GpSimd's add of y2 at the end of its step. The second power still separates LN2's normalise from any long GpSimd operation, so the add's move frees nothing on that side; it keeps GpSimd's carry and k2 from standing behind it (0.35 of wait for relu at k2 is gone with relu ahead): 6.3 to 6.5 a step, 624 to 629. If the add at the end delays the next power (GpSimd waits 3 us there, so it should not) or slows mixing beside it: 631 or more.

All three missed what I expected of them (628 to 629, 622 to 627, 624 to 629), and none is better than o_2pow by more than the intervals. best1's start gives nothing, as in o_pow; best2's full steps are mostly 6.51 to 6.65, as o_2pow's; best3's mixing is at 1.59 beside the add. Order with two powers (630.8 us, 2.7% under the kernel before and 9.4% under the change) is what these runs lead to.

## Why the prediction was partly right

The sign was right, and so was the ring as the mechanism of the longer step. The total was 24.5 us short of the measured +46.4 of the profiled spans, by these steps:
- **Clock, forecast 0, measured 18.5** (263.0 - 244.5 of fill2). This is the step that failed. I noted that TensorE would be busy some 5.7 us of 8.15, and gave the low clock 0.04 because its pause of 2 us "is shorter than that one" of [rows 9]. One stretch without any matmul says at what level the clock stands there, not when it starts to fall; fold_first and fill2 show that the length of one pause was the wrong measure here. The rival was mis-sized as well: the clock fell in about 17 of 28 steps and cost 1.1 us in each, since the second path has slack, not 2.5 in every one. My own sign, a granted clock below 0.95 in the loop, did point to it.
- **Start, forecast -4, measured +1.4.** The all-reduce did come earlier; what failed is "the power of that step now stands behind the all-reduce" without a price for it beyond the bound of 0, which the result passed. The 6.88 of issue was in the trace of before, mostly in the shade.
- **Step at the full clock, forecast 8.15, measured 8.25** (fill2, mean of 28): +2.9. That it is so near is in part luck. The ring by itself was put at 7.98 with a G fold and 8.15 with a VW fold, and takes 8.14 and 8.27: the normalise pair takes 1.05 start to start, not 0.89, since GpSimd's add runs beside it, and the two aggregates 0.52, not 0.39, while the power and exp to mixing came out 0.08 and 0.09 shorter. The second path, for which I had added 0.08, did not set the step.
- **Last two intervals and tail, 18.2, measured 18.6** (7.58 + 5.89 + 5.10). **Hand-over, +2.5, measured +1.7**, with 5.38 us of SP where I had 4.3. **Later stages, 0, measured -1.8** (from the first scores on, 354.2 and 352.3), for which I have no cause.
- These make 18.5 + 5.4 + 2.9 + 0.4 - 0.8 - 1.8 = 24.6.
- The two-column power was taken at 0.716 and measured 0.70. That it costs nothing else was wrong in the better order, where it puts the add beside LN2's normalise (o_2pow against order, o_xf).
- The fold is 0.79 us for two matmuls of 64 rows and 308 columns: between the 0.52 and 1.04 I gave, and below the 0.91 up to which it is free; at the full clock VectorE does not wait behind it. Two matmuls of 308 columns over all 128 rows take 1.20 in the same step. With the rule of the Trainium skill that the prediction cites (TensorE: Matmul & The Clock Gate, Part 3) this agrees in part: the two overlap, but not wholly. No drain shows: the value matmuls follow it with no idle time in that step.
- *Faster, TensorE the bound* fell (b_less, b_less2), *no change* as well: VectorE had no idle time ahead of the maximum.
- Two sums of the prediction are off without weight in the outcome: 670.2 and 1.7 make 672, not 671, and the upper bounds of start, tail and end add up to +8, not +5, which would have put the top of the range at 689, still below 696.7.

## What to carry to other kernels

Taking work from an engine that is not the limit is not free if its clock follows its work: before costing a longer step, compare TensorE's idle time in it, all pauses together, with that of steps whose granted clock the profile shows, and cost the step at both levels. In a ring (operations of several engines that wait for one another in a circle), put work that nobody in the ring waits for behind the operation that the next engine waits for; here that one move was worth 51 us. And look what runs beside a VectorE operation with SBUF inputs when GpSimd's order changes.

## What the runs showed of the hardware

- The granted clock fell to a mean of 0.86 in a loop whose longest regular TensorE pause was about 1.9 us, and went to 0.99 with two useless matmuls more in each step. The six passes of the value and attention matmuls took 1.56 us at the full clock and 2.84 at the low one.
- An ordinary GpSimd operation behind a partition_all_reduce had 6.84 to 7.71 us of issue ahead of it in all 17 traces, the all-reduce 5.49 to 5.96; a two-column copy in between had none. The Trainium skill, GPSIMD Engine Reference, Instruction dispatch, gives about 6 us for the first call to a freshly loaded kernel, which fits the wait ahead of the all-reduce. What GpSimd does in either wait no run here shows.
- VectorE's normalise of 256 elements took 0.41 us alone and 0.81 beside a GpSimd add of 256, mixing 1.14 and 1.58; low parts with one PSUM input did not change.
